# Engine programs of a graph-network kernel: loops on the engines replaced by written-out turns

## The chip, the cores and the metric

The kernel runs on one core of a Trainium2 chip. The metric is the device time in microseconds (us), as the median of several executions.

## The reference

Four blocks follow each other; each adds its result to x and normalises the rows. They use the same dense 4096x4096 matrix `adj`, which holds mostly zeros, and x is 4096x128. The first block multiplies by `adj` six times with three-layer perceptrons behind each product, of which only the result of the last `v` is used, so that five products are needed. The second and third are graph convolutions with row degrees, the last multiplies by the transposed matrix.

```
u, v = x, ...
for _ in range(3):
    v = mlp_uv(adj @ u)
    u = mlp_vu(adj @ v)
x = layernorm(x + v)
d = (adj + I).sum(axis=1) ** -0.5          # 0 where infinite
x = layernorm(x + (d[:, None] * (adj + I) * d[None, :]) @ x @ W1.T + b1)
x = layernorm(x + relu((d[:, None] * (adj + I) * d[None, :]) @ (x @ W2) + b2))
x = layernorm(x + (adj.T @ x) / adj.sum(axis=0)[:, None])
```

## The kernel before

The work is eight sweeps over the matrix, each of eight turns; a turn makes one block of 512 output columns and reads up to eight 1 MB blocks of the matrix from HBM into four slots. Each block is two granules of 128x1024: ACT copies a granule to a rounded high part (`mat_hi`), DVE subtracts it from the raw values to a low part (`mat_lo`), and PE makes three products of each strip (high by high, low by high, high by low). In the second half of most sweeps a block also serves the next sweep (`part`), so that it is not read again. The work that ends a turn (the perceptron or the normalisation, its "tail") is laid in between the granules of the turn that follows it. Each engine has its own program, and the programs are tied by semaphores that count up. `run_turns` emits them: of each half sweep (group) the first turn or turns are written out where they differ, and the others are one loop on the engine, with addresses and wait values from registers.

Of the kernel before, what the change touches and what calls it, by code (L numbers as in the profile page):

```python
# [28 lines left out]
BLOCKS = NODES // BLOCK  # L29
HALF = BLOCKS // 2  # L30
# [16 lines left out]
KINDS = [MLP_U, MLP_U, MLP_U, MLP_U, MLP_LAST, CONV_1, CONV_2, HYPER]  # L47
# [9 lines left out]
GROUPS = [  # L57
    Group(0, 0, 0, +1, (0, 1, 2, 3, 4, 5, 6, 7), (), (), False),
    Group(0, 1, 4, +1, (4, 5, 6, 7), (0, 1, 2, 3), (2, 4, 5, 7), False),
    Group(1, 0, 7, -1, (4, 5, 6, 7), (), (), True),  # L60
    Group(1, 1, 3, -1, (0, 1, 2, 3), (7, 6, 5, 4), (2, 4, 5, 7), False),
    Group(2, 0, 0, +1, (3, 2, 1, 0), (), (), True),
    Group(2, 1, 4, +1, (5, 4, 6, 7), (2, 0, 1, 3), (2, 3, 5, 6), False),
    Group(3, 0, 7, -1, (4, 5, 6, 7), (), (), True),
    Group(3, 1, 3, -1, (1, 0, 2, 3), (5, 6, 7, 4), (2, 3, 5, 6), False),
# [11 lines left out]
def blocks_of(group):  # L77

    if not group.shared:  # L80
        return group.own
    return tuple(b for pair in zip(group.own, group.shared) for b in pair)

def granules_of(group):
    return GRANULES_PER_BLOCK * len(blocks_of(group))

def before(group, count):

    return sum(HALF * count(g) for g in GROUPS[:GROUPS.index(group)])
# [7 lines left out]
LONG_TAILS = (MLP_LAST,)  # L99

def turn_of(group, i, last=False):

    sweep, per_turn = group.sweep, granules_of(group)
    fresh = isinstance(i, int) and i == 0 and not group.second
    first_of_group = isinstance(i, int) and i == 0
    n = BLOCKS * sweep + HALF * group.second + i
    out = group.first_out + group.step * i
    tails = []  # L110
    if fresh:
        if sweep:
            tails.append(Tail(KINDS[sweep - 1], n - 1, out, sweep - 1, ALL))
    else:
        kind = KINDS[sweep]
        split = kind in LONG_TAILS
        second_turn = isinstance(i, int) and i == 1 and not group.second
        if split and not second_turn and (not group.second or first_of_group):
            tails.append(Tail(kind, n - 2, out - 2 * group.step, sweep, SECOND))
        tails.append(Tail(kind, n - 1, out - group.step, sweep, FIRST if split and not group.second else ALL))  # L120
    return Turn(group, i, n, out, tails, fresh, last, per_turn,
                before(group, granules_of) + i * per_turn,
                before(group, lambda g: len(blocks_of(g))) + i * len(blocks_of(group)))

def run_turns(eng, body):

    for group in GROUPS:
        split = KINDS[group.sweep] in LONG_TAILS
        at_end = group is GROUPS[-1]  # L130
        start = (int(split) if group.second else 1 + split)
        for i in range(start):
            body(turn_of(group, i))
        with eng.Fori(start, HALF - 1 if at_end else HALF) as i:
            body(turn_of(group, i))
        if at_end:
            body(turn_of(group, HALF - 1, last=True))

def tensor_places(turn, tail):  # L140
# [61 lines left out]
def gnn_stack(nc, stream, weights, mlp_biases, last_biases, conv_biases, constants, out):  # L202
# [5 lines left out]
    with ctx:  # L208
# [119 lines left out]
        def cols(block):  # L328
            return ds(block * BLOCK, BLOCK)
# [19 lines left out]
        def counting(group):  # L349

            counted = [k for k, g in enumerate(GROUPS) if g.counted]
            return int(counted[0] <= GROUPS.index(group) <= counted[-1] + 1)
# [9 lines left out]
        @block.sync  # L362
        def _(sp):
            def load_x(c):
                sp.dma_start(x_res[:, c * BLOCK:(c + 1) * BLOCK],
                             stream[c // TILES, :, (c % TILES) * BLOCK:(c % TILES + 1) * BLOCK])\
                  .then_inc(x_loaded[c], 16)

            def turn_loads(turn):
                first = ADJ if turn.group.sweep == len(KINDS) - 1 else ADJ_T  # L370
                for place, jb in enumerate(blocks_of(turn.group)):
                    if isinstance(turn.n, int) and turn.n == 0:

                        load_x(place)
                    number = turn.block0 + place
                    slot = place % RAW_SLOTS
                    if not (isinstance(number, int) and number < RAW_SLOTS):

                        sp.wait_ge(lo_done, GRANULES_PER_BLOCK * (number - RAW_SLOTS + 1) + counting(turn.group))  # L380
                    sp.dma_start(raw[:, slot, :],
                                 stream[ds(turn.out * BLOCKS + (first + jb), 1), :, :].rearrange("o p n -> (o p) n"))\
                      .then_inc(raw_loaded[slot], 16)

            run_turns(sp, turn_loads)

        @block.gpsimd
        def _(pool):
            nc.gpsimd.memset(ones[:], 1.0).then_inc(ones_set, 1)  # L390
            pool.wait_ge(ones_set, 1)
            nc.gpsimd.memset(row_sums[:], 0.0).then_inc(row_added, 1)

            nc.gpsimd.memset(normed_n[:, 0:1], 0.0).then_inc(saved, 1)
            for sweep in range(KINDS.index(MLP_LAST), len(KINDS)):
                group = GROUPS[2 * sweep]
                with pool.Fori(0, BLOCKS) as i:
                    tail = BLOCKS * sweep - FIRST_NORMED + i
                    out_block = group.first_out + group.step * i
                    if KINDS[sweep] == CONV_1:  # L400

                        pool.wait_ge(normed, tail)
                        pool.wait_ge(saved, tail + 1)
                        nc.gpsimd.tensor_tensor(x_bias[:], x_res[:, cols(out_block)],
                                                b_conv[:, 0:TILES, :].rearrange("p t f -> p (t f)"),
                                                ALU.add).then_inc(x_bias_ready, 1)
                    pool.wait_ge(normed, tail + 1)
                    if KINDS[sweep] == CONV_1:

                        nc.gpsimd.tensor_tensor(pool_scratch[:], ones[:], ones[:], ALU.add)  # L410
                    if KINDS[sweep] != HYPER:
                        nc.gpsimd.tensor_copy(x_res[:, cols(out_block)], normed_n[:]).then_inc(saved, 1)  # L412
                    else:
                        pool.dma_start(out[ds(out_block, 1), :, :].rearrange("o p n -> (o p) n"),
                                       normed_n[:]).then_inc(out_stored, 16)

                        pool.wait_ge(out_stored, 16 * (i + 1))
                        nc.gpsimd.tensor_tensor(pool_scratch[:], ones[:], ones[:], ALU.add).then_inc(saved, 1)
            pool.wait_ge(out_stored, 16 * BLOCKS)
# [3 lines left out]
        def _(act):  # L423
# [138 lines left out]
            load_constants()  # L562

            nc.scalar.activation(root[:], x_res[:, 0:TILES], ACT.Copy).then_inc(part_free, 2)
            run_turns(act, split_turn)
            finale, = turn_of(GROUPS[-1], HALF).tails
            for step in ("scale_out", "root"):
                tail_step(finale, step)
# [3 lines left out]
        def _(dve):  # L572
# [204 lines left out]
                granule(first, k)  # L777

            nc.vector.memset(newton[:], 0.0).then_inc(evacuated, 1)
            run_turns(dve, split_turn)  # L780
            finale, = turn_of(GROUPS[-1], HALF).tails
            count = [0]
            for step in ("sum", "moments", "norm", "normalise"):
# [4 lines left out]
        def _(pe):  # L788
# [121 lines left out]
                    if k == DEGREE_PLACE and isinstance(n, int) and n == DEGREE_TURN:  # L910
                        sum_degrees()

            run_turns(pe, products)
            tail_step(turn_of(GROUPS[-1], HALF).tails[0], "natural")

# [36 lines left out]
```

## Time and profile before

| | |
|---|---|
| Time, median of 3 runs | 1664.64 us (1663.4 to 1666.46) |
| Profiled execution, span | 1661.3 us, 24076 instructions |
| PE (matmuls) busy | 1602.0 us, 96% |
| DVE busy | 1422.3 us, 86% |
| ACT busy | 1071.8 us, 65% |
| DMA | 442.23 MB, mean 266 GB/s |

The median is that of the timed executions; the span is that of one execution under the profiler, and its own time is that span. Busy times of different engines overlap.
```text
span 1661.3 us, 24076 instructions
## 1 busy us (share of the span) xinstructions
PE 1602.0 (96%) x7016; PEld 1266.0 (76%) x7016; DVE 1422.3 (86%) x2052; ACT 1071.8 (65%) x1622; POOL 125.2 (8%) x63
## 2 busy tenths in 40 slices
PE   6999999999999999999999999988999999999997
PEld 4778777787877788778878688866888767777775
DVE  6888888988889888898886987779777899999997
ACT  6776666756676666766664656556555667766774
POOL 0000000000000000000000201003001124320111
PEclk9999999999999999999998999999999999999999
DMA  9886667766677666776665766657676779889995
GB/s 357 330 332 232 246 227 263 277 244 227 231 274 275 232 227 251 279 257 227 249 228 198 257 233 224 241 212 253 253 249 232 258 275 348 316 327 360 363 374 209
DMA packets 62973, 442.23 MB, mean 266 GB/s; under 512 B 7184, under 2 KB 7952, under 8 KB 9680
## 3 DMA queue, kind: packets, MB, share of 16 engines
q1 hardware_dynamic: 61056, 438.33, 71.9%
q0 software_dynamic: 640, 2.10, 0.3%
q10 hardware_dynamic: 1232, 1.25, 0.3%
q8 instruction: 22, 0.36, 0.1%
q14 instruction: 23, 0.19, 0.0%
HBM read 439.55 MB, written 2.10 MB: 266 GB/s over the span
## 4 chain that ended last, share of the span: by engine, by line
PE 74%; DVE 14%; issue 7%; DMA 2%; ACT 2%; DVEq 1%; ACTq 0%; SPq 0%; POOL 0%; POOLq 0%
PE acc L866 17%; PE acc L868 16%; PE acc L867 16%; DVE mat_lo L579 7%; PE part L866 5%; PE part L868 5%; PE part L867 5%; PE dense L798 4%; PE natural L815 2%; DMA raw<-stream 2%; DVE normed_n L677 1%; ACT mat_hi L436 1%; DVE stats L650 1%; PE natural L811 1%; DVE sum_n L633 1%
## 5 line engine op out<-in xcount | busy, mean ns | idle before, releaser
L579 DVE TENSOR_TENSOR mat_lo<-raw,mat_hi 128x1024 fp32r<-128x1024 f32 x832 | 1000.0, 1228 | 175.4 <-ACT mat_hi L436 150.9
L436 ACT ACTIVATE mat_hi<-raw 128x1024 fp32r<-128x1024 f32 x704 | 732.0, 1056 | 238.4 <-PE acc L868 108.6
L866 PE MATMUL acc<-mat_hi,u_hi 128*128 128x512 f32 x1664 | 698.7, 420 | 38.8 <-DVE mat_lo L579 31.7
L868 PE MATMUL acc<-mat_hi,u_lo 128*128 128x512 f32 x1664 | 653.4, 393 | 0.0
L867 PE MATMUL acc<-mat_lo,u_hi 128*128 128x512 f32 x1664 | 652.2, 392 | 0.0
L866 PEld LDWEIGHTS acc<-mat_hi,u_hi 128*128 128x128 f32 x1664 | 314.8, 189 | 144.2 <-DVE mat_lo L579 47.7
L867 PEld LDWEIGHTS acc<-mat_lo,u_hi 128*128 128x128 f32 x1664 | 315.3, 189 | 76.9 <-issue 18.7
L868 PEld LDWEIGHTS acc<-mat_hi,u_lo 128*128 128x128 f32 x1664 | 314.3, 189 | 68.1
L443 ACT ACTIVATE mat_hi<-raw 128x512 fp32r<-128x512 f32 x256 | 159.1, 624 | 102.5 <-PE part L868 91.4
L591 DVE TENSOR_TENSOR row_sums<-row_sums,raw 128x512 f32 x256 | 176.3, 689 | 4.4
L412 POOL COPY x_res<-normed_n 128x512 f32 x24 | 80.6, 3360 | 1186.3 <-DVE normed_n L677 1186.3
L866 PE MATMUL part<-mat_hi,u_hi 128*128 128x512 f32 x384 | 149.9, 390 | 0.0
L868 PE MATMUL part<-mat_hi,u_lo 128*128 128x512 f32 x384 | 149.7, 390 | 0.0
L867 PE MATMUL part<-mat_lo,u_hi 128*128 128x512 f32 x384 | 149.5, 389 | 0.0
L460 ACT ACTIVATE pre_t<-dense,b_mlp 128x512 f32<-128x512 f32 x80 | 54.7, 684 | 64.6 <-PE dense L798 64.1
L868 PEld LDWEIGHTS part<-mat_hi,u_lo 128*128 128x128 f32 x384 | 72.1, 188 | 15.1
L867 PEld LDWEIGHTS part<-mat_lo,u_hi 128*128 128x128 f32 x384 | 72.1, 188 | 14.9
L866 PEld LDWEIGHTS part<-mat_hi,u_hi 128*128 128x128 f32 x384 | 72.1, 188 | 14.8
L612 DVE SCALAR_TENSOR_TENSOR act_t<-pre_t 128x512 f32<-128x512 f32 x80 | 55.0, 688 | 14.4 <-ACT pre_t L460 14.4
L815 PE MATMUL natural<-w,act_t 128*128 128x128 f32 x320 | 46.3, 288 | 2.5 <-DVE act_t L612 2.5
L815 PEld LDWEIGHTS natural<-w,act_t 128*128 128x128 f32 x320 | 38.7, 191 | 12.6 <-issue 9.5
L443 ACT ACTIVATION_READ_ACCUMULATOR mat_hi<-raw x256 | 47.9, 187 | 0.0
(87 smaller groups left out, 687.5 us busy)
## 6 DMA issues: line engine op xcount, KB each, us to landing
raw<-stream SPq DMA_DIRECT2D x416, 1024.0 KB, 4.8
x_res<-stream SPq DMA_DIRECT2D x8, 256.0 KB, 11.0
out_blocks<-normed_n POOLq DMA_DIRECT2D x8, 256.0 KB, 2.8
w<-weights ACTq DMA_DIRECT2D x1, 512.0 KB, 8.5
b_conv<-conv_biases ACTq DMA_DIRECT2D x5, 64.0 KB, 16.5
partial<-last_biases ACTq DMA_DIRECT2D x1, 256.0 KB, 11.8
ident<-constants ACTq DMA_DIRECT2D x1, 128.0 KB, 11.0
b_mlp<-mlp_biases ACTq DMA_DIRECT2D x1, 2.0 KB, 6.5
```

The source lines that it names most:

```text
L412: nc.gpsimd.tensor_copy(x_res[:, cols(out_block)], normed_n[:]).then_inc(saved, 1)
L436: nc.scalar.activation(mat_hi[:, k % SPLIT_SLOTS, :], raw[:, slot, start:start + GRANULE], ACT.Copy).then_inc(hi_done, 1)
L443: done = nc.scalar.activation(mat_hi[:, k % SPLIT_SLOTS, t * BLOCK:(t + 1) * BLOCK], raw[:, slot, start + t * BLOCK:start + (t + 1) * BLOC ...
L460: nc.scalar.activation(pre_t[:], dense[k % 2][:], ACT.Identity, bias=b_mlp[:, bias:bias + 1]).then_inc(pre_ready[k], 1)
L579: nc.vector.tensor_tensor(mat_lo[:, k % SPLIT_SLOTS, :], raw[:, slot, start:start + GRANULE], mat_hi[:, k % SPLIT_SLOTS, :].bitcast(f32), ...
L591: nc.vector.tensor_tensor(row_sums[:, cols(turn.out)], row_sums[:, cols(turn.out)], raw[:, slot, start + t * BLOCK:start + (t + 1) * BLOCK ...
L612: nc.vector.scalar_tensor_tensor(act_t[:], pre_t[:], LEAK, pre_t[:], ALU.mult, ALU.max).then_inc(act_ready[k], 1)
L798: nc.tensor.matmul(dense[k][:], w[:, (tail.sweep % 2) * 3 + k, :], (act_t if k else out_t)[:], start=True, stop=True).then_inc(dense_done[ ...
L815: done = nc.tensor.matmul(natural[:, tile(c)], act_t[:, tile(c)], w[:, mlp * 3 + 2, :], start=False, stop=c == TILES - 1)
L866: nc.tensor.matmul(target, u_hi[parity][:, tile(jt)], hi, start=start, stop=False)
L867: nc.tensor.matmul(target, u_hi[parity][:, tile(jt)], lo, start=False, stop=False)
L868: done = nc.tensor.matmul(target, u_lo[parity][:, tile(jt)], hi, start=False, stop=stop)
```

## The change

`run_turns` calls the body for each of the 64 turns with plain numbers in place of a loop register, so that every address and every wait value is a constant in the instruction. All engine programs that use it change (SyncE's loads, ACT, DVE, PE), and the loop of GpSimd is written out too. Of the turns, 27 bodies stood in the program before, 16 of them as loop bodies that ran 53 times in all; after the change 64 bodies stand there. The operations, their order on each engine and their tiles are the same.

```diff
--- before.py
+++ after.py
@@ -123,18 +123,11 @@
                 before(group, lambda g: len(blocks_of(g))) + i * len(blocks_of(group)))
 
 
-def run_turns(eng, body):
+def run_turns(body):
 
     for group in GROUPS:
-        split = KINDS[group.sweep] in LONG_TAILS
-        at_end = group is GROUPS[-1]
-        start = (int(split) if group.second else 1 + split)
-        for i in range(start):
-            body(turn_of(group, i))
-        with eng.Fori(start, HALF - 1 if at_end else HALF) as i:
-            body(turn_of(group, i))
-        if at_end:
-            body(turn_of(group, HALF - 1, last=True))
+        for i in range(HALF):
+            body(turn_of(group, i, last=group is GROUPS[-1] and i == HALF - 1))
 
 
 def tensor_places(turn, tail):
@@ -382,7 +375,7 @@
                                  stream[ds(turn.out * BLOCKS + (first + jb), 1), :, :].rearrange("o p n -> (o p) n"))\
                       .then_inc(raw_loaded[slot], 16)
 
-            run_turns(sp, turn_loads)
+            run_turns(turn_loads)
 
 
         @block.gpsimd
@@ -394,7 +387,7 @@
             nc.gpsimd.memset(normed_n[:, 0:1], 0.0).then_inc(saved, 1)
             for sweep in range(KINDS.index(MLP_LAST), len(KINDS)):
                 group = GROUPS[2 * sweep]
-                with pool.Fori(0, BLOCKS) as i:
+                for i in range(BLOCKS):
                     tail = BLOCKS * sweep - FIRST_NORMED + i
                     out_block = group.first_out + group.step * i
                     if KINDS[sweep] == CONV_1:
@@ -562,7 +555,7 @@
             load_constants()
 
             nc.scalar.activation(root[:], x_res[:, 0:TILES], ACT.Copy).then_inc(part_free, 2)
-            run_turns(act, split_turn)
+            run_turns(split_turn)
             finale, = turn_of(GROUPS[-1], HALF).tails
             for step in ("scale_out", "root"):
                 tail_step(finale, step)
@@ -777,7 +770,7 @@
                 granule(first, k)
 
             nc.vector.memset(newton[:], 0.0).then_inc(evacuated, 1)
-            run_turns(dve, split_turn)
+            run_turns(split_turn)
             finale, = turn_of(GROUPS[-1], HALF).tails
             count = [0]
             for step in ("sum", "moments", "norm", "normalise"):
@@ -910,7 +903,7 @@
                     if k == DEGREE_PLACE and isinstance(n, int) and n == DEGREE_TURN:
                         sum_degrees()
 
-            run_turns(pe, products)
+            run_turns(products)
             tail_step(turn_of(GROUPS[-1], HALF).tails[0], "natural")
 
 
```

## Rows read from the trace of the kernel before

**Rows 1.** Busy time by stretch; (x) is the number of instructions, PEclk the granted clock.
```profile
core 0: us, PE busy (x) PEld busy (x) DVE busy (x) ACT busy (x) POOL busy (x), PEclk, DMA share, GB/s
...
305.00:410.00 105.00, 105.00 (x456) 83.13 (x455) 93.67 (x108) 66.67 (x131) 0.00 (x0) 1.00 0.68 246
...
510.00:610.00 100.00, 100.00 (x435) 79.39 (x434) 89.13 (x103) 63.80 (x127) 0.00 (x0) 1.00 0.67 244
...
1450.00:1560.00 110.00, 104.06 (x456) 81.61 (x455) 101.40 (x163) 77.89 (x87) 18.38 (x8) 1.00 0.91 346
```

**Rows 2.** Queue instructions of lines L134 (loop), L892 and L578 (waits); min/median/max ns.
```profile
L134 PEldq COMPARE_BRANCH  x53: 76/208/234, 64.9 to 1625.7; - x53
...
L892 PEldq ALU_OP  x659: 32/32/36, 42.6 to 1624.4; - x165
...
L578 DVEq ALU_OP  x659: 40/40/52, 43.8 to 1626.1; - x165
```

**Rows 3.** The page's DMA queues that carry instructions: packets, MB, share.
```profile
q8 instruction: 22, 0.36, 0.1%
q14 instruction: 23, 0.19, 0.0%
```

## The prediction

> Where the change acts, the kernel runs close to TensorE's own rate for most of the span. In two stretches of looped turns of the early sweeps PE is busy for 105.00 of 105.00 us and 100.00 of 100.00 us at the full granted clock, although the loops' instructions are in its queue there [rows 1]. In the last sweeps the engines and the DMA are all near their limits: between 1450 and 1560 us PE is busy for 104.06 of 110 us, DVE for 101.40, and the DMA share is 0.91 [rows 1].
>
> The change removes the loop ends and the arithmetic for addresses and wait values. On PE's queue that is 53 branches of 208 ns (11.0 us) and 659 additions of 32 ns for one wait alone (21 us); on DVE 659 of 40 ns (26 us) [rows 2]. Nearly all of it lies beside running work: the queue runs ahead of the engine, and PE without idle time cannot be paid back. So the 28 looped turns of sweeps 0 to 3 give nothing. The 25 looped turns of sweeps 4 to 7 have gaps; there a branch can stand in the hand-over from turn to turn. If all 25 did, they would give 25 x 0.208 = 5.2 us; I take about 3 us, since DVE and the DMA stay nearly full. 1664.6 - 3 gives about 1661.6 us.
>
> What it adds is code: 37 more written-out turns. The instruction queues move 0.55 MB now [rows 3]; with 64 turns in place of 27 I estimate 1.3 MB, small beside 442 MB. The first runs of the 27 present bodies show no idle PE in the early sweeps either.
>
> The strongest way to a slower kernel is code that arrives late behind the 1 MB loads: 0.3 us on each of the 37 new turns would be 11 us, 1676 us.
>
> I predict 1661.5 us, range 1652 to 1670, with chances of 0.46 for faster, 0.41 for the same and 0.13 for slower.

## The result, and the profile after

| | before | after |
|---|---|---|
| Time, median | 1663.88 us (1660.02 to 1666.46, 20 runs) | 1659.99 us (1656.45 to 1663.56, 20 runs) |
| Ratio after to before, 95% interval | | 0.998 (0.9973 to 0.9987) |
| Profiled execution, span | 1661.3 us, 24076 instructions | 1659.6 us, 18861 instructions |

The kernel became about 0.2% faster, 3.3 us by the ratio (the medians differ by 3.9 us). The profiled executions differ by 1.7 us only; single executions of one kernel spread over some 7 us, so one pair of spans says little, and stretches of the traces say more.

The page of the kernel after: busy times, the queues that carry instructions, and the chain of work that ended last, of which PE holds 73%.

```profile
span 1659.6 us, 18861 instructions
...
PE 1601.5 (97%) x7016; PEld 1265.3 (76%) x7016; DVE 1421.6 (86%) x2052; ACT 1072.0 (65%) x1622; POOL 125.0 (8%) x63
...
q8 instruction: 55, 0.90, 0.2%
q14 instruction: 37, 0.30, 0.0%
...
PE 73%; DVE 20%; DMA 4%; ACT 2%; issue 1%; ACTq 0%; SPq 0%; DVEq 0%; POOL 0%; POOLq 0%
```

The same 7016 matmuls take the same time. What is gone are 5215 instructions of the queues, net (24076 - 18861). The code fetched grew from 0.55 MB [rows 3] to 1.20 MB. The 659 additions at the line where PE waits for a granule [rows 2] are gone; all that PE's queue still records at that line are 71 semaphore instructions:

```profile
L885 PEldq EVENT_SEMAPHORE  x71: 51/51/51, 10.6 to 1624.1; - x71
```

The stretches that answer to [rows 1] in the kernel after (times from the span's start, as there):

```profile
305.00:410.00 105.00, 105.00 (x456) 83.08 (x455) 93.71 (x107) 66.84 (x133) 0.00 (x0) 1.00 0.70 244
...
510.00:610.00 100.00, 100.00 (x436) 79.38 (x435) 88.88 (x102) 63.78 (x127) 0.00 (x0) 1.00 0.70 246
...
1450.00:1560.00 110.00, 105.43 (x466) 83.62 (x465) 101.41 (x167) 78.07 (x87) 14.55 (x8) 1.00 0.94 352
```

The first two are unchanged: 456 matmuls in 105 us both times, 435 and 436 in 100 us. The last holds ten matmuls more (466 for 456) in the same 110 us, since the kernel is further on by then.

All three engines run the same instructions in the same order in both traces, so the start of the same DVE instruction can be compared, counted from each span's start:

| same DVE instruction, at (before) | after starts earlier by |
|---|---|
| 352.65 us | 0.32 us |
| 843.60 us (end of the fourth sweep) | 0.64 us |
| 1299.99 us (near the start of the second convolution) | 1.15 us |
| 1375.82 us (middle of it) | 2.04 us |
| 1477.60 us (last sweep begins) | 3.45 us |
| 1655.93 us (end) | 1.32 us |

The second convolution alone gives 2.30 us (3.45 - 1.15), smoothly from turn to turn: 0.18 us in each turn of its first half, about 0.36 us in each of its second. The 1.15 us before it hold two steps, of some 1.7 us each and against each other, that stand beside stretches at the lower of the two levels of TensorE's granted clock in the traces (0.50; the higher is 1.00): 10.2 us near 890 us after, where before had 13.7 us, and 3.4 us near 1160 us that before did not have there (before has 3.4 us near 1130 us instead). The last sweep is taken up below.

Here is what changed in one turn of the second half. An evacuation is the copy of a finished sum out of PE's accumulator `acc`; PE's next steps wait for it. ACT's evacuation at the turn's end, kernel before (columns: start, duration, engine, line, operation, tiles, count, idle time before it and what ended it):

```profile
1383.15 0.60 ACT L540 ACTIVATE out_t<-acc 128x512 f32 x1 [1.36 <-PE acc L874]
```

The same evacuation, kernel after:

```profile
1380.89 0.60 ACT L533 ACTIVATE out_t<-acc 128x512 f32<-128x512 f32 x1 [1.08 <-PE acc L867]
```

And what ACT's queue holds at that line before; after, only the ACTIVATE is left:

```profile
L540 ACTq ALU_OP  x23: 35/38/38, 67.8 to 1627.8; - x23
L540 ACT ACTIVATE out_t<-acc x16: 572/597/600, 42.2 to 1650.8; 128x512 f32 x13, 128x512 f32<-128x512 f32 x3
L540 ACTq FUSED_REGOPS  x13: 46/51/52, 67.9 to 1627.8; - x13
```

The bank of `acc` depends on the loop register, and its address is formed behind the semaphore wait: in the trace's records the wait stands on the first of these register instructions, and the ACTIVATE starts 0.22 us after that one. PE gives the same figure. In the turn shown PE's first product of the next turn, which follows this turn's last product, starts 0.42 us ahead of the evacuation before (1383.15 - 1382.73) and 0.20 us ahead of it after (1380.89 - 1380.69). PE, kernel before:

```profile
1382.73 0.45 PE L866 MATMUL acc<-mat_hi,u_hi 128*128 128x512 f32 x1
```

PE, kernel after:

```profile
1380.69 0.45 PE L859 MATMUL acc<-mat_hi,u_hi 128*128 128x512 f32 x1
```

The register work behind the wait cost 0.22 us. DVE has the same in its sum with `x_res`, where the address of the block follows the wait; the sum starts 1.27 us after the first of the four instructions before it (1388.37 - 1387.10), and 1.16 us after (1386.00 - 1384.84). DVE, kernel before:

```profile
1387.10 1.12 DVE L633 SCALAR_TENSOR_TENSOR sum_n<-natural,scale_out,b_conv 128x128 f32<-128x128 f32 x4
1388.37 0.69 DVE L639 SCALAR_TENSOR_TENSOR sum_n<-sum_n,x_res 128x512 f32<-128x512 f32 x1
```

DVE, kernel after:

```profile
1384.84 1.12 DVE L626 SCALAR_TENSOR_TENSOR sum_n<-natural,scale_out,b_conv 128x128 f32<-128x128 f32 x4
1386.00 0.69 DVE L632 SCALAR_TENSOR_TENSOR sum_n<-sum_n,x_res 128x512 f32<-128x512 f32 x1
```

That is 0.11 us. The two together, 0.33 us, are near the 0.36 us that such a turn gained; whether they make it is what the experiments ask.

### The profile page after: what moved, and what is told of

The parts are those of the page before. It is cut to its first block, busy times and chain, and to the rows that moved or that the text cites. A ratio compares the mean times of both kernels' runs of the same rounds, so it can differ in the third digit from the quotient of the medians.

```text
span 1659.6 us, 18861 instructions
## 1 busy us (share of the span) xinstructions
PE 1601.5 (97%) x7016; PEld 1265.3 (76%) x7016; DVE 1421.6 (86%) x2052; ACT 1072.0 (65%) x1622; POOL 125.0 (8%) x63
## 4 chain that ended last, share of the span: by engine, by line
PE 73%; DVE 20%; DMA 4%; ACT 2%; issue 1%; ACTq 0%; SPq 0%; DVEq 0%; POOL 0%; POOLq 0%
PE acc L859 16%; PE acc L861 16%; PE acc L860 16%; DVE mat_lo L572 12%; PE part L859 5%; PE part L861 5%; PE part L860 5%; PE dense L791 4%; DMA raw<-stream 4%; PE natural L808 2%; DVE normed_n L670 1%; DVE stats L643 1%; ACT mat_hi L429 1%; PE natural L804 1%; DVE u_lo L686 1%
## 5 line engine op out<-in xcount | busy, mean ns | idle before, releaser
L584 DVE TENSOR_TENSOR row_sums<-row_sums,raw 128x512 f32<-128x512 f32 x256 | 176.3, 688 | 4.5
L405 POOL COPY x_res<-normed_n 128x512 f32<-128x512 f32 x24 | 81.1, 3379 | 1181.2 <-DVE normed_n L670 1181.2
L436 ACT ACTIVATION_READ_ACCUMULATOR mat_hi<-raw 128x1 f32 x256 | 47.9, 187 | 0.0
```

The costliest lines, as they stand in the source:

```text
L436: done = nc.scalar.activation(mat_hi[:, k % SPLIT_SLOTS, t * BLOCK:(t + 1) * BLOCK], raw[:, slot, start + t * BLOCK:start + (t + 1) * BLOC ...
L584: nc.vector.tensor_tensor(row_sums[:, cols(turn.out)], row_sums[:, cols(turn.out)], raw[:, slot, start + t * BLOCK:start + (t + 1) * BLOCK ...
```

## The experiments

Theory A: the gain comes from register instructions of ACT and DVE that stood behind a semaphore wait. Theory B, the prediction's: loop ends, PE's branches above all. One line shows the second convolution in every trace, the first to the last of the eight sums with `x_res`; before:

```profile
L639 DVE SCALAR_TENSOR_TENSOR sum_n<-sum_n,x_res x8: 691/693/693, 1317.0 to 1462.5; 128x512 f32<-128x512 f32 x8
```

and after:

```profile
L632 DVE SCALAR_TENSOR_TENSOR sum_n<-sum_n,x_res x8: 691/692/693, 1315.6 to 1459.0; 128x512 f32<-128x512 f32 x8
```

That is 145.5 us and 143.4 us.

### PE alone written out

The loops of the other engines stay.

```diff
+def run_written(body):
+    for group in GROUPS:
+        for i in range(HALF):
+            body(turn_of(group, i, last=group is GROUPS[-1] and i == HALF - 1))
...
-            run_turns(pe, products)
+            run_written(products)
```

> Only PE's program is written out; the other engines keep their loops. Theory A: at most a few tenths of a us, 1663 to 1664.5 us, ratio 0.9993 to 1.0003. Theory B: PE's 53 branches of 208 ns are gone, so most of the gain comes, about 1661 us, ratio 0.998 to 0.9985.

Measured: 1664.93 us against 1663.27 us, ratio 1.0008 (0.9997 to 1.0019). The second convolution, 145.6 us:

```profile
L646 DVE SCALAR_TENSOR_TENSOR sum_n<-sum_n,x_res x8: 692/693/693, 1316.6 to 1462.2; 128x512 f32<-128x512 f32 x8
```

Theory B falls for PE: with its loops gone nothing is gained. The loop ends of ACT and DVE, with branches of 45 and 56 ns in the trace of the kernel before, are not tried by this.

### ACT and DVE alone written out

```diff
-            run_turns(act, split_turn)
+            run_written(split_turn)
...
-            run_turns(dve, split_turn)
+            run_written(split_turn)
```

> Only the programs of ACT and DVE are written out; PE, GpSimd and the loads keep their loops. Theory A: the whole gain or nearly, about 1660.5 us, ratio 0.9975 to 0.9987. Theory B: no gain or that of two engines' short branches, 1663 to 1664.5 us, ratio 0.9993 to 1.0003.

Measured: 1659.35 us against 1663.27 us, ratio 0.9975 (0.9963 to 0.9987). The second convolution takes 143.5 us:

```profile
L646 DVE SCALAR_TENSOR_TENSOR sum_n<-sum_n,x_res x8: 691/692/693, 1314.0 to 1457.5; 128x512 f32<-128x512 f32 x8
```

As much as the whole change gave lies in these two programs. Address work and loop ends went together here; the putback below tells them apart.

### The last two sweeps alone written out

```diff
         at_end = group is GROUPS[-1]
+        if group.sweep >= KINDS.index(CONV_2):
+            for i in range(HALF):
+                body(turn_of(group, i, last=at_end and i == HALF - 1))
+            continue
         start = (int(split) if group.second else 1 + split)
```

> All engines except GpSimd are written out in the last two sweeps alone (second convolution and the transposed product, 13 of the 53 looped turns); the first six sweeps keep their loops. Theory A: the hand-overs from ACT and DVE to PE are exposed in these sweeps, where the two traces drift apart by 2.3 us in one sweep, so most of the gain comes with them: about 1661.5 us, ratio 0.998 to 0.999. Theory B (an equal price for each loop turn): 13/53 of 3.3 us, 0.8 us, ratio 0.9995.

Measured: 1660.2 us against 1663.27 us, ratio 0.9983 (0.9972 to 0.9994). Most of the gain comes with 13 of the 53 looped turns; an equal price for each turn would have given 0.9995, just outside the interval. The second convolution takes 143.4 us:

```profile
L643 DVE SCALAR_TENSOR_TENSOR sum_n<-sum_n,x_res x8: 692/692/692, 1314.0 to 1457.4; 128x512 f32<-128x512 f32 x8
```

### The addresses behind the waits put back by register

All is written out, but in the turns that were looped the evacuations, the operand `u`, and the sums with `x_res` take their bank or block by way of a register that holds 0, copied anew in each turn.

```diff
+        def by_register(eng, value, top=BLOCKS - 1):
+            return value if not LOOPED[0] else value + zeros[eng.engine] if value < top else value - zeros[eng.engine]
...
-                    nc.scalar.activation(out_t[:], bank_of(acc, turn.n), ACT.Copy).then_inc(evacuated, 1)
+                    nc.scalar.activation(out_t[:], bank_of(acc, by_register(act, turn.n, 1000)), ACT.Copy).then_inc(evacuated, 1)
...
-                    x_here = x_res[:, cols(where)]
+                    x_here = x_res[:, cols(by_register(dve, where))]
```

> All turns stay written out, without loops or branches. In the turns that used to be looped, only the operands of a few ACT and DVE instructions in each turn's tail and its evacuation take their block number from a register again, so that one to three register instructions stand between a semaphore wait and the instruction that was waiting. Theory A (these register instructions behind a wait are the exposed cost: 0.22 us at ACT's evacuation, 0.115 us at DVE's sum of the second convolution): the time goes back to that of the kernel before, 1663 to 1665 us, ratio 0.9993 to 1.0005. Theory B (loop ends and branches, on PE above all, were the cost): the gain stays, about 1660.5 us, ratio 0.998.

Measured: 1660.93 us against 1663.27 us, ratio 0.9984 (0.9971 to 0.9996). By the time this is a miss: the median stayed near that of the changed kernel, and the interval, which ends at 0.9996, reaches only the edge of what theory A expected. By the trace the second convolution went back to 145.1 us, 1.7 of the 2.1 us:

```profile
L658 DVE SCALAR_TENSOR_TENSOR sum_n<-sum_n,x_res x8: 691/692/694, 1316.8 to 1461.9; 128x512 f32<-128x512 f32 x8
```

No loop is left in this kernel, so that loop ends, of whatever engine, cannot be what came back.

The traces can also be compared over whole stretches. In the stretches below TensorE's granted clock is 1.00 in all of these traces. The table has what each kernel gains on the kernel before, in us, by the starts of the same DVE instructions:

| stretch, at (before) | after | ACT and DVE alone | PE alone | last two sweeps | addresses put back |
|---|---|---|---|---|---|
| 158.70 to 843.60 us | 0.38 | 0.33 | 0.01 | -0.03 | 0.34 |
| 925.40 to 1090.30 us | 0.04 | 0.04 | 0.01 | 0.01 | 0.03 |
| 1170.01 to 1299.99 us | 0.13 | 0.13 | 0.00 | 0.00 | 0.13 |
| 1299.99 to 1477.60 us | 2.30 | 2.30 | -0.09 | 2.27 | 0.41 |
| sum | 2.85 | 2.80 | -0.07 | 2.25 | 0.91 |

So these addresses make 1.9 of the 2.3 us of the second convolution. The half microsecond of the stretches ahead of it stayed when they were put back: it also lies in the programs of ACT and DVE, but in instructions that were not put back. By the trace the time should have gone up by 1.9 us on that of the changed kernel; the median is up by 0.9 us (1660.93 against 1659.99), and its interval is too wide to tell the two apart. The cost was then made larger.

### Twenty more register instructions in front of a wait, or behind it

Ten additions, each followed by an instruction that sets the register back to 0 (a multiplication in the source, a move in the trace), in each turn's evacuation of `acc`, in the written-out kernel: once behind the wait, once ahead of it. In both, the evacuation's address comes from a register in all 64 turns. The diff is that of the kernel with them behind; in the other the call stands one line higher, in front of the wait.

```diff
+        def late_zero(eng):
...
+            for step in range(10):
+                eng.reg_add(spare[eng.engine], spare[eng.engine], step + 1)
+                eng.reg_mul(spare[eng.engine], spare[eng.engine], 0)
+            return eng.snap(spare[eng.engine], min_val=0, max_val=1)
...
                     act.wait_ge(granule_used, turn.granule0 + turn.granules)
+                    zero = late_zero(act)
-                    nc.scalar.activation(out_t[:], bank_of(acc, turn.n), ACT.Copy).then_inc(evacuated, 1)
+                    nc.scalar.activation(out_t[:], bank_of(acc, turn.n + zero), ACT.Copy).then_inc(evacuated, 1)
```

> All turns stay written out. In each of the 64 turns ten dependent register additions that leave the bank number as it was are put between the semaphore wait and the evacuation of the accumulator on ACT or DVE, with the three register instructions that form its address. Theory A (register work behind a wait is exposed, about 0.07 us for each instruction at the evacuation): 0.7 to 0.9 us more for each evacuation, exposed in the last three sweeps, where PE waits for the hand-over, and hidden in the sweeps in which PE is never idle: 5 to 15 us above the changed kernel's 1660 us, ratio to the kernel before 1.001 to 1.007. Theory C (such register instructions cost nothing, and the gain of the change is only where the clock falls and how the loads land): about 1660 us, ratio 0.998.

> The same ten register additions, but in front of the wait; only the three instructions that form the address stay behind it. Theory A: the ten run while the engine still works or waits, so they cost nothing; the three behind the wait take back a part of the gain: 1660 to 1663 us, ratio 0.998 to 0.9995, and 4 to 14 us below the kernel with the ten behind the wait. If register instructions cost by their count, wherever they stand, the two kernels take the same time.

Measured against 1663.69 us: behind the wait 1680.73 us, ratio 1.0111 (1.0096 to 1.0126); ahead of it 1667.15 us, ratio 1.0023 (1.0013 to 1.0033). The place makes 13.6 us with the same instructions, near the top of what was expected, and theory C, that such instructions cost nothing, falls. Both kernels came out slower than expected: the expectations counted ten instructions, the edit put in twenty. The evacuation of the same turn as above, behind:

```profile
1388.21 0.60 ACT L547 ACTIVATE out_t<-acc 128x512 f32 x1 [2.52 <-PE acc L876]
```

and ahead:

```profile
1386.80 0.60 ACT L547 ACTIVATE out_t<-acc 128x512 f32 x1 [1.29 <-PE acc L882]
```

Against the 1.08 us of the changed kernel, the idle time is 1.44 us longer with the twenty and the address instructions behind the wait, and 0.21 us longer with the twenty ahead, which is the price of the three address instructions that stay behind. The twenty alone make 1.23 us. Why "ahead" still lost: in the first halves of the second to the seventh sweep the evacuation is DVE's. Kernel ahead:

```profile
507.84 1.22 DVE L586 TENSOR_TENSOR mat_lo<-raw,mat_hi 128x1024 fp32r<-128x1024 f32 x1
509.36 0.69 DVE L764 TENSOR_TENSOR out_t<-acc,partial 128x512 f32<-128x512 f32 x1 [0.30 <-issue]
```

and the same, kernel after:

```profile
506.79 1.22 DVE L572 TENSOR_TENSOR mat_lo<-raw,mat_hi 128x1024 fp32r<-128x1024 f32 x1
507.93 0.69 DVE L749 TENSOR_TENSOR out_t<-acc,partial 128x512 f32<-128x512 f32 x1
```

The 1.22 us of `mat_lo` do not cover the queue's work here (the twenty take 1.4 us by its records, from 507.6 us on), and the evacuation starts 0.38 us later behind its `mat_lo` (1.52 for 1.14 us). PE's next product waits for it; kernel ahead:

```profile
510.10 1.12 PE L806 MATMUL dense<-out_t,w 128*128 128x512 f32 x2 [0.16 <-DVE out_t L764]
```

The loss stays: between 158 and 747 us this trace loses 4.1 us against that of the kernel after. In the early sweeps the place makes little difference, other than expected: between 158.70 and 843.60 us the trace with the twenty behind loses 4.1 us against that of the kernel before, the one with them ahead 3.8 us. The 13.6 us come almost wholly from the last sweeps, the second convolution (149.3 us behind, 144.3 us ahead) and the sweep that follows it.

## Why the prediction was right in its number and wrong in its reason

The main cause of the outcome: in the loops, ACT and DVE formed addresses by register instructions that stood behind a semaphore wait, so that the engine whose data had come still had to wait for its own queue (0.22 us at ACT's evacuation, 0.11 us at DVE's sum); written out, the addresses are constants. With ACT and DVE alone written out the kernel took 1659.35 us against 1663.27 us, ratio 0.9975, as much as the whole change gave (0.998); with PE alone written out 1664.93 us, ratio 1.0008. The second convolution, from the first to the last of the eight DVE sums with `x_res`, takes 145.5 us before, 143.4 us after, 143.5 us with ACT and DVE written out, 145.6 us with PE written out, and 145.1 us when all is written out but the addresses behind the waits come by way of a register again. Over the stretches in which TensorE's granted clock was 1.00 in all of these traces, the change gains 2.85 us, and putting these addresses back takes 1.9 us of it away.

The traces show that the register instructions behind the wait held back the instruction that follows them: the idle time of ACT ahead of the evacuation of `acc` (the copy of a finished sum out of PE's accumulator) shrank from 1.36 to 1.08 us when the register instructions went, and grew to 2.52 us with twenty more of them behind the wait, but only to 1.29 us with the twenty ahead of it. By ACT's queue records of that turn, the twenty behind the wait begin at 1386.8 us, 1.4 us before the evacuation (1388.21), and the twenty ahead of it at 1384.5 us, 2.3 us before the evacuation (1386.80).

Point by point:

- The time. Predicted 1661.5 us in a range of 1652 to 1670 us; measured 1659.99 us. The direction was forecast with a chance of 0.46. That the number came so near is in part luck: 3 us was a choice between 0 and 5.2 us for a cost that turned out to be nothing, and the range would also have held a kernel that had not changed at all (1663.88 us).
- The step that failed is the term "a branch can stand in the hand-over from turn to turn": a loop branch of 208 ns on PE, exposed where one turn passes to the next in the 25 looped turns of the last four sweeps, 25 x 0.208 = 5.2 us, taken as 3 us. Its size is near the 3.3 us measured, but its mechanism gives nothing: with PE's 53 branches gone and the other loops kept, the ratio was 1.0008 (0.9997 to 1.0019). The place was right in part: of the 2.85 us that the traces show at the same clock, 2.30 us lie in the second convolution, the seventh of the eight sweeps, but only 0.17 us in the clear stretches of the two sweeps ahead of it. The prediction had priced PE's branches and the additions ahead of waits, and had not asked which register instructions stand behind a wait. They are few: at ACT's evacuation up to two additions and one FUSED_REGOPS instruction, 0.22 us in a turn of the second convolution; at DVE's sum one, 0.11 us.
- That nearly all of the register work lies beside running work was right. 659 additions of 32 ns on PE and 659 of 40 ns on DVE went away, and a stretch of 105 us in the early sweeps (305 to 410 us) holds 456 matmuls before and after. In the kernel before, PE's queue ran 45 of its additions and 3 of its branches in that stretch, and PE was busy for 105.00 of the 105.00 us.
- That the 28 looped turns of the first four sweeps give nothing was nearly right: by 844 us the changed kernel is 0.64 us ahead, of which 0.38 us came after 158.70 us. Register work in these sweeps is not free by itself, though: with twenty more register instructions ahead of the wait in each evacuation the trace fell 4.1 us behind that of the changed kernel between 158 and 747 us.
- The code. The prediction estimated 1.3 MB in place of 0.55 MB, and named 11 us as the price if it came late behind the loads. It is 1.20 MB, and no sign of a late arrival shows: from 305 to 410 us PE is still busy for 105.00 of 105.00 us, and from 158.70 to 843.60 us the trace gains 0.38 us.
- The prediction took 3 of the 5.2 us since DVE and the DMA stay nearly full in the last sweeps. The runs do not show that the last sweep takes anything back. Up to its start the profiled execution is 3.45 us ahead, at its end 1.32 us, and over the whole span ACT's waits for loads grew from 20.3 to 36.8 us. Waits for loads in the kernel before:

```profile
ACT mat_hi L436 <- DMA raw<-stream: 20.3, 22, 2.1
```

  after (total us, times, longest):

```profile
ACT mat_hi L429 <- DMA raw<-stream: 36.8, 42, 3.0
```

  and with PE alone written out, which gained nothing:

```profile
ACT mat_hi L443 <- DMA raw<-stream: 42.3, 45, 2.5
```

  That trace lost 2.6 us against the kernel before in the last sweep, and the one with the addresses put back 1.8 us. ACT's waits for loads are 34.8 us or more in every trace but that of the kernel before. This speaks for the one profiled execution of the kernel before having been quick there, rather than for a loss by the change; with one trace of that kernel it stays open.

Open: putting the addresses back returned most of the gain of the second convolution, but the time stayed at 1660.93 us (0.9971 to 0.9996 of before), an interval that holds both a return of 1.9 us and none. What the rest of ACT's and DVE's work in the loops gave, their loop ends and the wait values that are computed between two waits among it, was not tried by itself; in the stretches at the same clock it is 0.9 of the 2.85 us. The last sweep is not among these stretches.

## What to carry to other kernels

In this kernel PE's register work in the loops was hidden (ratio 1.0008 without it), and so were twenty more instructions ahead of the wait at ACT's evacuation in the turn shown (idle for 1.29 us against 1.08, and the 0.21 us between them is the address behind the wait), but not those at DVE's, 1.4 us beside a `mat_lo` of 1.22 us; what counted was the address that is formed behind the wait, on the engine whose result the others wait for (0.22 us at ACT's evacuation, 0.11 us at DVE's sum). Look in the trace for register instructions at the line of an evacuation or of a dependent step, and compare the gap ahead of it in looped and in written-out turns, before pricing branches by their number. Where the gain is some tenths of a us for each turn, compare the same instruction in both traces, stretch by stretch, and only over stretches in which the granted clock is the same, since single executions here spread over some 7 us. Look at the traces of other variants too before a difference is put down to the change: here the trace of the kernel before was the one that stood out in the last sweep.

## What the runs showed of the hardware that was not expected

PE's branches of 208 ns at 53 loop ends cost nothing that could be measured (ratio 1.0008 without them, 0.9997 to 1.0019), with PE 96% busy. Register instructions ahead of a wait are not free either: ten additions with ten moves took DVE's queue 1.4 us by their records, more than the 1.14 us that one `mat_lo` gives, and the rest came through to PE (0.16 us idle ahead of its next product in the turn shown). The granted clock fell from 1.00 to 0.50, for 3.4 to 13.7 us at a time, where PE had run the narrow matmuls of the row degrees (128x1) or, at some places, had waited, at lengths that differ between the traces; what makes it fall they do not show. The kernel before, ahead of such a stretch and in it (PE's degree sums, L835, begin at 877.76 us):

```profile
877.76 6.56 PE L835 MATMUL degree_sums<-ones,row_sums 128*128 128x1 f32 x43
850.00:880.60 30.60, 30.59 (x151) 24.69 (x150) 25.08 (x27) 19.65 (x28) 0.00 (x0) 1.00 0.65 240
880.60:894.30 13.70, 13.70 (x53) 12.50 (x53) 1.38 (x3) 2.34 (x2) 0.00 (x0) 0.50 0.17 72
```

The kernel after, ahead of a stretch that the kernel before does not have at that place; PE had been busy for 9.77 of 12.40 us:

```profile
1146.00:1158.40 12.40, 9.77 (x45) 7.27 (x44) 12.22 (x30) 7.40 (x14) 4.34 (x3) 1.00 0.81 289
1158.40:1161.80 3.40, 3.40 (x13) 3.01 (x13) 3.40 (x7) 2.06 (x4) 0.00 (x0) 0.51 0.45 111
```

At that place the kernel before had PE busy for 10.23 of 12.00 us, and its clock stayed at 1.00:

```profile
1148.00:1160.00 12.00, 10.23 (x47) 7.63 (x45) 11.82 (x28) 6.40 (x13) 4.21 (x3) 1.00 0.86 293
1160.00:1163.00 3.00, 2.11 (x13) 1.94 (x14) 3.00 (x4) 3.00 (x5) 0.00 (x0) 1.00 0.35 145
```

In the pair compared here such a difference of 3.4 us at the granted clock of 0.50 moved everything behind it by some 1.7 us, half the gain of the change, once in each direction (near 890 and near 1160 us).
